# Cross-attention rewritten on 32-row tiles, with the exponential written straight as the operand of the product with the values

### What does this kernel compute?

```python
x = x + xattn(layernorm(x), ctx)          # x, ctx: 64 sequences x 64 tokens x 128
x = x + moe_ffn(layernorm(x))             # 8 experts, top 2, capacity 20 of each sequence

# xattn: 16 heads of 8
qh, kh, vh = heads(q @ Wq.T + bq), heads(k @ Wk.T + bk), heads(k @ Wv.T + bv)
scores = einsum('bhqd,bhkd->bhqk', qh, kh) / sqrt(8)
out = einsum('bhqk,bhkd->bhqd', softmax(scores), vh)
return merge(out) @ Wo.T + bo
```

### Which lines change?

The scores are made on four row groups of 32 partitions (four heads each). Each step takes four sequences and eight heads; two steps make a quad of sequences, 32 steps in all. The scores are made once for the row maxima, and again turned (keys on the partitions), in the next step, where a further product with a split of the maxima into two fp32r parts subtracts them in PSUM. ScalarE's exponential then reads PSUM and writes the operand of the product with the values, whose last two columns are ones and give the row sums. So the subtraction, the sums, the division of the probabilities, their transposes and the copy of these on the other engines are no longer made; the division acts on the weighted values. The projections of the next 512 tokens are spread over the four steps ahead of their use. All loops of this stage are written out, and the second normalisation is applied behind the loop. The diff, cut to its core (the old functions are in the listing above):

```diff
+GROUPS = 4
+GROUP = P // GROUPS
+QUAD = 4
+QUADS = SEQS // QUAD
+STEPS = 2 * QUADS
+VCOLS = 2 * HEAD + 2
...
+ONCE = dict(wq=D, wo=D, wox=2 * D, aug=QUAD * P)
...
+            def ln1(m):
+                u = m % 2
+                used(pool, s_xnt, m - 1)
+                pool.wait_ge(s_mv, 4 * (m + 1))
                 g.tensor_scalar(var_eps[:, u, :], meanvar[:, u, :, 1], EPS, None, ALU.add).then_inc(s_ve, 1)
+                g.tensor_scalar(neg_mean[:, u, :], meanvar[:, u, :, 0], -1.0, None, ALU.mult).then_inc(s_neg, 1)
+                pool.wait_ge(s_ve, m + 1)
                 g.tensor_tensor(rstd[:, u, :], var_eps[:, u, :], half_neg[:, :], ALU.pow).then_inc(s_rstd, 1)
+                pool.wait_ge(s_neg, m + 1)
+                pool.wait_ge(s_rstd, m + 1)
+                for t in range(4):
+                    g.tensor_scalar(xn_ring[:, u, t, :], x_all[:, 4 * m + t, :], neg_mean[:, u, t:t + 1],
+                                    rstd[:, u, t:t + 1], ALU.add, ALU.mult).then_inc(s_xn, 1)
+            def mask_k(m):
+                u = m % 2
+                pool.wait_ge(s_k, m + 1)
+                used(pool, s_ts, 4 * (m - 1))
+                g.tensor_tensor(kx[:, u, :, :, :],
+                                k_plain[:, :].rearrange("p (b k) -> p b k", b=8).unsqueeze(2)
+                                .to_broadcast([P, 8, 2, SEQ]),
+                                cv["mj"].unsqueeze(1).unsqueeze(3).to_broadcast([P, 8, 2, SEQ]),
+                                ALU.mult).then_inc(s_kx, 1)
...
+            def q_copy(m):
+                u = m % 2
+                act.wait_ge(s_qp, m + 1)
+                used(act, s_ts, 4 * (m - 1))
+                for i in range(2):
+                    ins = s.activation(qx[:, u, :, i, :], ps[:, 7, :].rearrange("p (b q) -> p b q", b=8),
+                                       ACT.Identity, bias=cv["bqm"][:, i:i + 1], scale=cv["mi"][:, i:i + 1])
+                ins.then_inc(s_q, 1)
...
+            def v_copy(m):
+                u = m % 2
                 act.wait_ge(s_vp, m + 1)
...
+                if m == 0:
+                    act.wait_ge(s_zero, 4)
+                used(act, s_pv, 4 * (m - 1))
+                for j in range(2):
+                    rows = slice(j * SEQ, (j + 1) * SEQ)
+                    ins = s.copy(v_diag[rows, u, :, :, j * HEAD:(j + 1) * HEAD],
+                                 ps[rows, 7, :].rearrange("p (b g d) -> p b g d", b=8, d=HEAD))
+                ins.then_inc(s_v, 1)
+            def exponential(t):
+                act.wait_ge(s_ts, t + 1)
+                used(act, s_pv, t - 1)
+                s.activation(probs_t[:, t % 2, :, :], ps[:, 2:4, :], ACT.Exp, scale=HEAD ** -0.5).then_inc(s_exp, 1)
+            def o_copy(n):
+                act.wait_ge(s_ot, n + 1)
                 used(act, s_pj, n - 1)
+                s.copy(ot_ring[:, n % 2, :], ps[:, 5, 0:2 * P]).then_inc(s_otc, 1)
...
+            for t in range(STEPS + 2):
+                if 1 <= t <= STEPS:
+                    exponential(t - 1)
+                if t % 2 == 1 and t >= 3:
+                    o_copy((t - 3) // 2)
+                project_copies(t // 4 + 1, t % 4)
...
+            def turned_copy(m):
+                u = m % 2
+                dve.wait_ge(s_xnt, m + 1)
+                used(dve, s_qp, m - 1)
+                v.tensor_copy(xnt_ring[:, u, :], ps[:, 7, :]).then_inc(s_xntc, 1)
...
+            def maximum(t):
+                dve.wait_ge(s_sc, t + 1)
+                used(dve, s_ml, t)
+                v.tensor_reduce(row_max[:, :], ps[:, 0:2, :].rearrange("p b (n k) -> p (b n) k", k=SEQ), X, ALU.max
+                                ).then_inc(s_mx, 1)
+            def split_maximum(t):
+                group = maxima[:, t % 2 * SEQ:(t % 2 + 1) * SEQ].rearrange("p (b c) -> p b c", b=2)
+                hi, lo = group[:, :, 0:2 * QUAD], group[:, :, 2 * QUAD:4 * QUAD]
+                found = row_max[:, :].rearrange("p (b c) -> p b c", b=2)
+                if t == 0:
+                    dve.wait_ge(s_zero, 2)
+                used(dve, s_mt, t)
+                dve.wait_ge(s_mx, t + 1)
+                v.tensor_copy(hi, found).then_inc(s_mh, 1)
+                dve.wait_ge(s_mh, t + 1)
+                v.tensor_tensor(lo, found, hi.bitcast(F32), ALU.subtract).then_inc(s_ml, 1)
+            def maxima_copy(t):
+                rows = slice(t % 2 * SEQ, (t % 2 + 1) * SEQ)
+                dve.wait_ge(s_mt, t + 1)
+                used(dve, s_ts, t - 1)
+                v.tensor_copy(maxima_t[rows, :], ps[rows, 6, 0:P]).then_inc(s_mtc, 1)
...
+            def weighted(n):
+                return ps[:, 4, 0:QUAD * GROUPS * VCOLS].rearrange("p (g c) -> p g c", c=VCOLS)
+            def denominator(n):
+                dve.wait_ge(s_pv, 2 * n + 2)
+                used(dve, s_on, n)
+                v.reciprocal(rden[:, :].rearrange("p (g j) -> p g j", j=2), weighted(n)[:, :, 2 * HEAD:VCOLS]
+                             ).then_inc(s_rd, 1)
+            def normalise(n):
+                dve.wait_ge(s_rd, n + 1)
+                used(dve, s_ot, n - 1)
+                v.tensor_tensor(o_rows[:, n % 2, :].rearrange("p (g j d) -> p g j d", j=2, d=HEAD),
+                                weighted(n)[:, :, 0:2 * HEAD].rearrange("p g (j d) -> p g j d", j=2),
+                                rden[:, :].rearrange("p (g j) -> p g j", j=2).unsqueeze(3)
+                                .to_broadcast([P, QUAD * GROUPS, 2, HEAD]), ALU.mult).then_inc(s_on, 1)
...
+            def add_residual(n):
+                if n % 2 == 0:
+                    dve.wait_ge(s_xb, n // 2 + 1)
                 dve.wait_ge(s_pj, n + 1)
+                v.tensor_tensor(x1_all[:, 2 * n:2 * n + 2, :],
+                                ps[:, 5, 2 * P:4 * P].rearrange("p (t d) -> p t d", t=2),
+                                x1_all[:, 2 * n:2 * n + 2, :], ALU.add).then_inc(s_x1, 1)
...
+            def ln2_stats(n):
                 dve.wait_ge(s_x1, n + 1)
...
+                used(dve, s_mv2, 2 * n)
+                for t in range(2):
+                    v.bn_stats(stats2[:, t, :], x1_all[:, 2 * n + t, :]).then_inc(s_bn2, 1)
+                for t in range(2):
+                    dve.wait_ge(s_bn2, 2 * n + t + 1)
+                    v.bn_aggr(meanvar2[:, 2 * n + t, :], stats2[:, t, :]).then_inc(s_mv2, 1)
+            for t in range(STEPS + 5):
+                m, i = t // 4, t % 4
+                if t % 2 == 1 and 0 <= (t - 3) // 2 < QUADS:
+                    denominator((t - 3) // 2)
+                    normalise((t - 3) // 2)
+                if t % 2 == 0 and 0 <= (t - 6) // 2 < QUADS:
+                    ln2_stats((t - 6) // 2)
+                if m + 2 < MACROS:
+                    ln1_stats(m + 2, i)
...
+            def project_k(m):
+                u = m % 2
+                pe.wait_ge(s_ctx[u], 16 * (m // 2 + 1))
                 used(pe, s_v, m)
+                mm(ps[:, 7, :], wk_sb, ctx_ring[:, u, :], start=True, stop=True).then_inc(s_kp, 1)
+            def turn_x(m):
+                u = m % 2
+                pe.wait_ge(s_xn, 4 * (m + 1))
+                pe.wait_ge(s_k, m + 1)
                 for t in range(4):
+                    ins = turn(ps[:, 7, t * P:(t + 1) * P], xn_ring[:, u, t, :], ident)
+                ins.then_inc(s_xnt, 1)
+            def project_q(m):
+                u = m % 2
+                pe.wait_ge(s_xntc, m + 1)
+                mm(ps[:, 7, :], wq_sb, xnt_ring[:, u, :], start=True, stop=True).then_inc(s_qp, 1)
+            def project_v(m):
+                u = m % 2
+                pe.wait_ge(s_q, m + 1)
+                for b in range(8):
+                    for j in range(2):
+                        ins = mm(ps[j * SEQ:(j + 1) * SEQ, 7, b * SEQ:(b + 1) * SEQ],
+                                 ctx_ring[:, u, b * SEQ:(b + 1) * SEQ], wv_sb[:, j * SEQ:(j + 1) * SEQ],
+                                 start=True, stop=True)
                 ins.then_inc(s_vp, 1)
...
+            def project(m, i):
+                if m < MACROS:
+                    (project_k, turn_x, project_q, project_v)[i](m)
+            def scores(t):
+                rows = [slice(r * GROUP, (r + 1) * GROUP) for r in range(GROUPS)]
+                if t < STEPS:
+                    if t == 0:
+                        pe.wait_ge(s_bo, 1)
+                    if t % 4 == 0:
+                        pe.wait_ge(s_q, t // 4 + 1)
+                        pe.wait_ge(s_kx, t // 4 + 1)
+                    used(pe, s_mx, t)
+                if t > 0:
+                    if t == 1:
+                        pe.wait_ge(s_aug, 1)
+                    pe.wait_ge(s_mtc, t)
+                    used(pe, s_exp, t - 1)
+                for b in range(QUAD):
+                    cols = slice(b * P, (b + 1) * P)
+                    def pair(of, r):
+                        at = of // 2 % 2 * QUAD + b
```

(215 more changed lines are left out.)

239 lines of the change are left out of this document (48 added, 191 removed).

### What did one profiled run look like?

The page is one execution under the profiler, slowest core; times in us unless marked ns, Lnnn a source line. Parts: engine busy times, 40 slices in busy tenths (PEclk is TensorE's granted clock), DMA queues, the critical chain, the costliest instruction groups (busy, mean ns, idle before and its releaser), DMA issues.

```text
span 455.3 us, 10848 instructions
## 1 busy us (share of the span) xinstructions
PE 396.3 (87%) x3238; PEld 313.2 (69%) x3238; DVE 390.4 (86%) x774; ACT 301.9 (66%) x796; POOL 226.6 (50%) x208
## 2 busy tenths in 40 slices
PE   3997888899899877754776899999999999998996
PEld 2663555555555546752554899989898989897996
DVE  3999999999999996998998689898999989887553
ACT  1585999999999996411555776757665666775321
POOL 3887989999999975762666004040412314000000
PEclk9999999999999995755779999999999999999999
DMA  8341000000000000040000001020202000000023
GB/s 237 105 143 55 1 1 1 0 0 0 0 0 0 0 1 1 0 129 0 0 0 1 1 1 30 36 65 1 65 0 63 0 0 0 0 0 1 26 71 92
DMA packets 12216, 12.85 MB, mean 28 GB/s; under 512 B 672, under 2 KB 8992, under 8 KB 12192
## 3 DMA queue, kind: packets, MB, share of 16 engines
q1 hardware_dynamic: 12192, 12.54, 9.1%
HBM read 10.44 MB, written 2.10 MB: 28 GB/s over the span
## 4 chain that ended last, share of the span: by engine, by line
PE 42%; DVE 11%; issue 2%; ACT 2%; POOL 1%; DVEq 1%; POOLq 0%; ACTq 0%
PE ps L1156 6%; PE ps L1158 6%; PE ps L1157 6%; PE ps L1220 3%; PE ps L1210 3%; PE ps L1175 3%; PE ps L1176 3%; PE ps L1178 3%; PE ps L1183 2%; PE ps L1180 2%; PE ps L1139 2%; PE ps L1128 2%; DVE onehot L903 1%; DVE h_all L810 1%; DVE gated_lo L931 1%
## 5 line engine op out<-in xcount | busy, mean ns | idle before, releaser
L662 ACT CAST gated_hi<-gated 128x320 fp32r<-128x320 f32 (+1 forms) x128 | 58.7, 459 | 41.1 <-DVE gated L947 37.5
L947 DVE TENSOR_TENSOR gated<-ps,silu 128x320 f32<-128x320 f32 (+1 forms) x128 | 62.7, 490 | 17.0 <-ACT silu L676 4.1
L1156 PE MATMUL ps<-slots_hi,w_lo 128*128 (+1 forms) x224 | 69.7, 311 | 0.7 <-ACT comb_t L650 0.7
L1158 PE MATMUL ps<-slots_hi,w_hi 128*128 (+1 forms) x224 | 69.1, 308 | 0.0
L1157 PE MATMUL ps<-slots_lo,w_hi 128*128 (+1 forms) x224 | 69.0, 308 | 0.0
L448 POOL TENSOR_TENSOR probs<-probs,rden 128x1024 f32<-128x1024 f32 x32 | 61.0, 1906 | 12.1 <-DVE rden L774 11.7
L438 POOL TENSOR_TENSOR k_diag<-k_all,late_sb 128x1024 f32<-128x1024 f32 x32 | 61.1, 1910 | 2.4 <-PE ps L1039 2.4
L1039 PE MATMUL ps<-k_diag,q_diag 128*128 128x512 f32 x128 | 60.3, 594 | 0.0
L481 POOL CAST w_hi<-w_raw 128x896 fp32r<-128x896 f32 x8 | 7.7, 957 | 104.1 <-PE ps L1183 104.1
L931 DVE TENSOR_TENSOR gated_lo<-gated,gated_hi 128x320 fp32r<-128x320 f32 x96 | 53.6, 559 | 1.1
L676 ACT ACTIVATE silu<-ps 128x320 f32<-128x320 f32 x96 | 41.8, 436 | 12.2 <-PE ps L1158 10.8
(11 more groups left out here) (107 smaller groups left out, 888.7 us busy)
## 6 DMA issues: line engine op xcount, KB each, us to landing
w_raw<-in_w SPq DMA_DIRECT2D x8, 448.0 KB, 3.4
ctx_ring<-in_ctx_t SPq DMA_DIRECT2D x8, 256.0 KB, 2.8
x_all<-in_x SPq DMA_DIRECT2D x8, 256.0 KB, 6.3
w_raw<-in_w SPq DMA_DIRECT2D x8, 256.0 KB, 3.7
out<-out_ring SPq DMA_DIRECT2D x8, 256.0 KB, 2.3
late_sb<-in_late SPq DMA_DIRECT2D x1, 278.5 KB, 5.4
early_sb<-in_early SPq DMA_DIRECT2D x1, 193.0 KB, 2.4
```

What stands on the lines that cost most here:

```text
L662: s.copy(gated_hi[rows, part % 2, c, :], gated[rows, c % 2, :]).then_inc(s_ghi, 1)
L947: v.tensor_tensor(gated[rows, c % 2, :], ps[rows, bank, 0:PS], silu[rows, c % 2, :], ALU.mult).then_inc(s_gt, 1)
L1156: mm(to, w13_lo[:, u, cols], hi, start=True, stop=False)
L1158: mm(to, w13_hi[:, u, cols], hi, start=False, stop=True).then_inc(done, 1)
```

### How fast was the old version?

| | before |
|---|---|
| time, median of 3 | 460.37 us (459.91 to 460.66) |
| span of the profiled execution | 455.3 us |
| PE (TensorE matmuls) busy | 396.3 us, 87% |
| DVE (VectorE) busy | 390.4 us, 86% |
| ACT (ScalarE) busy | 301.9 us, 66% |
| POOL (GpSimd) busy | 226.6 us, 50% |

### Did it help?

The kernel now needs 2.0% more time.

| | before | after |
|---|---|---|
| time, median | 460.51 us (459.91 to 461.0) | 471.04 us |
| span of the profiled execution | 455.3 us | 469.6 us |
| ratio, undisturbed runs | 1 | 1.0199, 95% interval 1.0162 to 1.0235 |

The changed kernel is 2% slower. (One of its four runs, at 487.81 us, was disturbed and is left out of the ratio.)

What follows compares the result with a forecast made beforehand. It took the round trip between engines to set the pace: from near 20 us, 32 steps of 4.5 us end at 164 us, plus 8 us draining and 18 us normalisation: 190 us, some 5 us earlier; 455 us, range 432 to 484 us.

Steps and rivals of the forecast that it cites:

- row groups that fail to overlap: Score products in the loop: without full overlap 2.4 us instead of 1.5 us a step, kernel 484 us; slower overall 0.41.
- head start: Before the loop: only the first 512 tokens are projected ahead, so it starts near 20 us instead of near 36 us.
- With 0.1 us of waiting the step is 4.5 us: Each loop step: one round trip of scores, maximum, split, transpose, copy or value products sets the pace; 4 us before.
- The value products: In each loop step, after the transpose on PE: 16 products, estimated at 0.8 us.
- 8 us of draining: Behind the loop: after 32 steps end at 164 us, draining takes 8 us.
- 18 us for the second normalisation: Behind the loop: the second normalisation, no longer overlapping the loop, takes 18 us.
- the rest stays: After the second normalisation: everything later in the kernel takes as long as before.
- the forecast 190 us: End of the second normalisation: expected at 190 us, some 5 us earlier than the 195.25 us before.

### Why was the prediction wrong?

The prediction was 455 us, slightly faster; measured were 471.04 us. It named slower as nearly as likely, but by way of row groups that fail to overlap, and that did not happen.

**The main cause.** The change takes work from VectorE, ScalarE and GpSimd and puts the pace on TensorE. The loop before was paced at 4.13 us for two sequences of 16 heads; a step of the new one (four sequences, eight heads) does as much and takes 4.675 us at full clock. Over 31 steps that is 16.9 us, and it uses up the whole head start of 16.8 us that the projections in the loop give. It is shown by leaving work out: without 14 of a step's 16 products with the values a step took 4.29 us and the kernel 0.9953 of the time before (the change: 1.0199); without the scores made a second time, turned, a step took 4.30 us at full clock (the one run of that kernel took 481.95 us all the same, with long spells of half clock). What remains of the 14.3 us by which the profiled span grew is 8.4 us of slower steps in the loop, two at its start and the rest in spells of half clock, and 5.8 us behind the loop.

**The head start** was sized at 16 us (start near 20 instead of 36 us): right, the first row maximum came at 20.20 instead of 36.96 us.

**The overlap of the row groups** was the strongest doubt: 1.5 us expected for the block of score products of a step, 2.4 us feared. It took 1.45 us, and with 24 instead of 40 records 1.09 us. The Trainium skill, page "TensorEngine Tiling (Array Packing)", section Key Properties, says that different tiles can execute weight loads and products in parallel. The trace agrees: at 0.13 us for a 128-column fp32 record on the whole array the block's 32 fp32 records would take 4.1 us one after the other, and the whole block took 1.45 us.

**"With 0.1 us of waiting the step is 4.5 us"** is the first step that failed. It priced only the round trip from the scores by VectorE's maximum and the transpose to the next scores, and that was nearly right (4.62 us). But in every second step the output product (1.02 us) and a projection (1.06 us) stand between the scores and the transpose on TensorE; they are longer than the maximum and its split (1.8 us), so that step runs on TensorE from end to end, 4.73 us. The value products took 1.04 us, not 0.8 us. Together the step was 0.17 us longer, 5.6 us in 32 steps.

**The clock** was not in the sum, and this is the larger miss. After short idle times (0.94 us in all between 66 and 68 us, then a fall at 68.6 us) it was granted at 0.50 for spells of 3 to 7 us; these and the first two steps, at half speed, cost nearly all of 8.4 us in the loop. With products of the unit matrix in TensorE's gaps of the loop the later spells vanished in the profiled execution, the last maximum came 5.6 us earlier, and the kernel took 1.0104 of the time before. So about half of the loss is the clock's, by experiment (the intervals of the two ratios still overlap a little, 1.0162 to 1.0235 and 1.0036 to 1.0173); the full-clock step still leaves the kernel slower.

**Behind the loop** the prediction had 8 us of draining, 18 us for the second normalisation, which no longer overlaps the loop, and "the rest stays". That was nearly right. The drain took 9.8 us (178.2 to 188.0 us), part of it at half clock: the output product took 1.9 and 2.0 us there, against 1.02 us in the loop. The normalisation took 18.7 us, until 206.7 us. The rest grew by 2.9 us: 0.6 us to the first one-hot, and 2.3 us in the gathering and the expert products, where TensorE's granted clock was 0.50 in the first 14 us, against 0.67 before (that this is the reason is not shown).

So the normalisation ended at 206.7 us instead of the forecast 190 us: 14.2 us of the 16.7 us are the loop (5.6 us of full-clock steps, 8.4 us of slower ones, 0.2 us of start), 2.5 us the drain and the normalisation. With the 2.9 us of the rest that is the whole 19.6 us by which the profiled span missed the one that was implied (455.3 - 5 = 450 us).

**What the lost overlap costs.** That the normalisation stood behind the loop was priced rightly, but it is also what could be won back. With it moved into the loop, and such products of the unit matrix (fillers) in TensorE's gaps there and behind it, the kernel took 0.9998 of the time before; from the last maximum to the first one-hot it was 42.4 us instead of 50.2 us. In one profiled execution each, the earlier normalisation alone made this stretch 43.1 us and the fillers alone 50.6 us, so there it was the overlap that counted. In the kernels' times the two are not separated: the fillers without the earlier normalisation gave 1.0231, and the earlier normalisation without fillers 1.0141, both with wide intervals.

### What carries over to other kernels?

Taking work off three full engines buys only the distance to the fourth: add up that engine's own work for every step, the ones that coincide in alternate steps too, before pricing the trip between engines. A loop that hands TensorE work in line with another engine's short waits can also expose it to its lower clock, as here, so price the step at both levels. And a stage that ran beside the loop's end is paid in full once it is put behind the loop: here moving it back shortened that stretch by 7 to 8 us, so price that variant too.

### What did the runs show of the hardware that had not been expected?

In a loop in which TensorE was 94% busy (37.5 of 40 us), spells of half clock of 3 to 7 us followed idle times of 0.94 us in all (66 to 68 us, and 106 to 108 us) and 1.4 us (163 to 166 us). Other gaps of the same length, as at 88, 127 and 146 us, were followed by none. With four filler products in each four steps the profiled execution had no spell from 34 to 177 us.

At the start the granted clock in the profile's rows can read 1.00 while products run at half speed: the first projection of 512 columns took 2.05 us at 4.5 us, and the same shape still 2.06 us at 32.4 us, where 1.06 us is usual later. The kernel before, with its projections in one dense run, had them at 1.02 us from 16.7 us on. That the denser start is the reason is not shown, for the same start came out differently from one execution to the next: without most of the value products (left out from the third step on) the second step took 4.6 us, where it took 6.8 us in the change, and with the normalisation in the loop and fillers the rows show 0.50 from 20 to 48 us, with steps of up to 7.5 us instead of 4.7.
